# Two attentions' scores in fp32 on four 32-row slots of TensorE, in place of bf16 stacks

## The chip, the cores and the metric

The kernel runs on all 8 cores of one Trainium2 chip. Each core does two of the 16 sequences ("tiles" 0 and 1, 128 rows of 256 values each) on its own; nothing is exchanged. The metric is the device time in microseconds of the slowest core. All times of a trace below are from the profile of one execution, on its slowest core.

## The reference

Four residual steps on x of 16 x 128 x 256, with a context of 16 x 128 x 64:

```
x = x + xattn0(layernorm(x), ctx, ctx)    # A: 32 query heads of 8, 8 key/value heads, softmax
x = x + moe(layernorm(x), ...)            # B: top 2 of 8 experts (256-128-256, silu) + a shared one
x = x + xattn1(layernorm(x), ctx, ...)    # C: 16 heads of 16, q = x Wq, k and v = ctx Wkv, causal, Wout
x = x + bitffn(layernorm(x), w1, w2)      # D: 256-1024-256, int8 activations, ternary weights, gelu
```

In A the context itself is key and value: scores are `q . ctx / sqrt(8)`, so four query heads share one key head. In C keys and values are projections of the context. Everything is fp32 in the reference.

## The kernel before

The work is cut into named parts (A1, A2, ..., D4; `A2.1/0` is part A2, piece 1, tile 0). PROGRAMS lists for each engine, by hand, the order in which it walks its parts; an engine waits in that order. TensorE fills a PSUM buffer (`fill`, L276 on), another engine reads it. PSUM buffers come from two rings: four "small" of one bank and two "big" of two banks, and a fill waits for the reader of the ring's previous holder. FILL adds filler matmuls (ones times ones, 512 columns, L289) ahead of some parts; they have no result.

How a score is made in A. Products of bf16 are cheap on TensorE, fp32 is wanted, so each number is split in three bf16 pieces (value, rest, rest of the rest), and stacks of six pieces (48 rows for head size 8) give all needed cross products in one bf16 matmul. KS (L944 on) splits the keys and K1 transposes the stacks. A1h on ScalarE and A1l on VectorE split the normalised x into the query stack, A1 transposes it (16 transposes of 128x128 per tile), A2 computes scores with queries on the partitions (two row slots of 64), and VectorE's TENSOR_REDUCE (L1068) takes the negative maximum of eight heads at a time. POOL (two_parts, L837 and L838) writes that maximum as two bf16 columns into the query stack; A3 transposes the stack again; A4 computes the scores a second time, keys on the partitions, the maximum now being subtracted inside the product; ScalarE takes the exponential (L699), A5 multiplies with the values in four 32-column slots, the ones column giving the sum, A6 transposes back and VectorE divides and adds to x.

C is the same with 16 heads of 16 (stacks of 96 and 98 rows): K2 gives keys and values, K3 transposes key stacks, C2 is the query projection, C3 and C5 transpose query stacks without and with the maximum, C4 and C6 are the scores, each begun by a matmul of the mask (L558) and then one per head (L562), C7 the values, C8, C9, C10 the way back. B1 to B6 are the experts, fp32 products of 512 columns (L506); S1, S2, SA, SQ, SF make the ternary weights between them, on all engines; D1 to D4 are the last feed-forward. ScalarE's gelu (D2, L773) needs another function table than the exponential.

SP issues all loads in one queue: x of tile 0, context, x of tile 1, gate weights, the two 1 MB expert weights, then WkvT and the transposed context, w2T, f1T, WqT, WoutT, f2T.

Of the kernel before, what the change touches and what calls it, by code (L numbers as in the profile page):

```python
# [77 lines left out]

PROGRAMS = {
    "tensor": """
        K1/0 A1.0/0 A1.1/0 A2.0/0 A2.1/0 A3.0/0 A4.0/0 A2.2/0 A1.0/1 A3.1/0 A2.3/0 A1.1/1 A2.0/1 A3.2/0 A4.1/0 A3.3/0
        A2.1/1 A4.2/0 A3.0/1 A5.0/0 A4.3/0 A2.2/1 A3.1/1 K2/0 A2.3/1 A5.1/0 A4.0/1 A6.0/0 A4.1/1 A3.2/1 A6.1/0 K2/1
        A3.3/1 A4.2/1 A5.0/1 A4.3/1 K3.0/0 A6.0/1 B1/0 A5.1/1 B2/0 B3/0 A6.1/1 B5.0/0 B4/0 S1.0/0 B5.1/0 S1.1/0 B1/1  # L90
        B6.0/0 B5.2/0 B2/1 B6.1/0 B3/1 B5.0/1 B4/1 C1/0 B5.1/1 K3.1/0 C2/0 B6.0/1 B5.2/1 C3.0/0 C3.1/0 B6.1/1 C4.0/0
        K3.0/1 C4.1/0 K3.1/1 C1/1 C5.0/0 C2/1 C5.1/0 C6.0/0 S2/0 C6.1/0 C3.0/1 C3.1/1 C7.0/0 C4.0/1 C7.1/0 C4.1/1 C8/0
        C9/0 C5.0/1 C10/0 C5.1/1 C6.0/1 C6.1/1 C7.0/1 C7.1/1 D1/0 C8/1 D2.0/0 D2.1/0 C9/1 C10/1 D1/1 D2.0/1 D3.0/0
        D2.1/1 D3.1/0 D4/0 D3.0/1 D3.1/1 D4/1
        """,
    "scalar": """
        A1h/0 K1/0 A1h/1 A1.1/0 A3.0/0 A4.0/0 A1.0/1 A3.1/0 A1.1/1 A4.1/0 A3.3/0 A4.2/0 A4.3/0 A3.1/1 K2/0 A5.1/0 A4.0/1
        A4.1/1 K2/1 A4.2/1 A4.3/1 B1/0 S1.0/0 B2/0 S1.1/0 B3/0 B4/0 B5.0/0 B5.1/0 B1/1 S2.0/0 B5.2/0 B2/1 S2.1/0 B3/1
        B4/1 B5.1/1 C2/0 K3.1/0 B5.2/1 C3.1/0 K3.0/1 C1/1 C5.0/0 C2/1 C6.0/0 C6.1/0 C3.1/1 C7/0 C9/0 C6.0/1 C6.1/1 C7/1
        D1/0 C9/1 D2.0/0 D2.1/0 D1/1 D2.0/1 D2.1/1 D3.0/0 D3.1/0 D3.0/1  # L100
        """,
    "gpsimd": """
        A0/0 A0/1 Z2/0 A2.0/0 Z0/0 KV/0 A2.1/0 A2.2/0 A2.3/0 A2.0/1 A2.1/1 A2.2/1 A2.3/1 K3/0 B0/0 SA1/0 B0/1 K3/1
        SQ1.0/0 C0/0 SQ1.1/0 SQ1.2/0 SA2/0 Z1/0 SQ1.3/0 C0/1 C4.0/0 C4.1/0 SQ2.0/0 SQ2.1/0 SQ2.2/0 C4.0/1 SQ2.3/0 C4.1/1
        D0/0 D0/1
        """,
    "vector": """
        A0/0 Z/0 A0n/0 KS/0 A1l/0 A0/1 A1.0/0 A0n/1 A2.0/0 A2.1/0 A1l/1 A2.2/0 A2.3/0 A2.0/1 A3.2/0 A2.1/1 A3.0/1 A5.0/0
        A2.2/1 A2.3/1 K2/0 A6.0/0 A3.2/1 A6.1/0 A3.3/1 B0/0 K2/1 A5.0/1 B0n/0 K3.0/0 A5.1/1 A6.0/1 B2/0 B2s/0 A6.1/1
        B0/1 B3/0 B0n/1 S1.0/0 B4/0 S1.1/0 SF1.0/0 B2/1 B6/0 B2s/1 C0/0 C0n/0 B5.0/1 B3/1 C1/0 B4/1 C2/0 SF1.1/0 C3.0/0  # L110
        SF1.2/0 B6/1 C0/1 C4.0/0 C0n/1 C4.1/0 K3.1/1 SF1.3/0 C5.1/0 C2/1 S2/0 C3.0/1 SF2.0/0 C4.0/1 C8/0 C4.1/1 C5.0/1
        SF2.1/0 C10/0 C5.1/1 D0/0 D0m/0 D0n/0 SF2.2/0 SF2.3/0 C8/1 D2.0/0 D2.1/0 D2c.0/0 C10/1 D0/1 D0m/1 D2c.1/0 D0n/1
        D2d.0/0 D2d.1/0 D2.0/1 D2.1/1 D2c.0/1 D2c.1/1 D2d.0/1 D2d.1/1 D3.1/1 D4/0 D4/1
# [21 lines left out]
def ring_uses(which, size):

    at, order = {}, []
    for part, tile in PROGRAM["tensor"]:
        if part in PARTS and PARTS[part][0] == which:
            at[part, tile] = (len(order), order[-size] if len(order) >= size else None)  # L140
            order.append((part, tile))
# [1117 lines left out]
```

## Time and profile before

| | us |
|---|---|
| median of 3 runs | 109.34 |
| lowest, highest run | 109.3, 111.58 |
| the profiled execution, its time | 108.98 |
| its span on the slowest core | 107.2 |
| spans of the eight cores | 106.2 to 107.2 |

| engine | busy us | share of the span |
|---|---|---|
| TensorE, matmuls | 94.3 | 88% |
| TensorE, weight loads | 55.9 | 52% |
| VectorE | 84.7 | 79% |
| ScalarE | 55.1 | 51% |
| POOL | 37.5 | 35% |

The span is from the first to the last instruction on the slowest core; the device time lies 1.8 us over it in the profiled execution. A busy share counts an instruction from start to end, and matmuls overlap, so the net pace of TensorE is read from the distances between starts, not from their lengths. Of the matmul time 20.0 us are fillers.

### The profile page before, as it was taken

The numbers are of one execution on the slowest core, as the hardware profiler recorded it, in microseconds if no ns is written. First come the engines' busy times: TensorE is split into PE (matmuls) and PEld (weight loads), VectorE is DVE, ScalarE is ACT, GpSimd is POOL, SyncE is SP. The second block draws the span as 40 slices with busy tenths as digits, with TensorE's granted clock in tenths as the row PEclk, the third lists the DMA queues.
The fourth block names the chain that finished last, engine by engine and source line by source line (L and its number), as shares of the span: only waits on it lengthen the run. The fifth ranks groups of instructions, "written<-read, shape, count | busy, mean of one in ns | idle before, by whom it ended". The sixth has DMA issues, their size and how long they took to land.

```text
span 107.2 us, 1969 instructions; the slowest of 8 cores (106.2 to 107.2 us)
## 1 busy us (share of the span) xinstructions
PE 94.3 (88%) x704; PEld 55.9 (52%) x704; DVE 84.7 (79%) x203; ACT 55.1 (51%) x92; POOL 37.5 (35%) x78
## 2 busy tenths in 40 slices
PE   2999998999999399999999999799979899269970
PEld 1346564425454155795449887586745544034540
DVE  3894999988958996859677999588978866897961
ACT  5023789798987405874418635765206464016220
POOL 3207353125201743030899904529952000200000
PEclk9999999999999999999999999999999999985997
DMA  2659999999500000000000000000000000000002
GB/s 68 103 116 270 292 277 295 341 308 238 202 6 0 0 0 3 0 0 3 0 0 6 0 0 0 0 6 0 0 0 0 9 0 0 0 0 0 6 0 98
DMA packets 7946, 7.09 MB, mean 66 GB/s; under 512 B 960, under 2 KB 7872, under 8 KB 7936
## 3 DMA queue, kind: packets, MB, share of 16 engines
q1 hardware_dynamic: 7936, 6.96, 23.3%
q8 instruction: 6, 0.10, 0.4%
q14 instruction: 4, 0.03, 0.1%
HBM read 6.70 MB, written 0.26 MB: 65 GB/s over the span
## 4 chain that ended last, share of the span: by engine, by line
PE 63%; DVE 24%; ACT 5%; POOL 4%; issue 3%; POOLq 0%
PE small L289 10%; PE big L506 10%; PE small L536 7%; DVE neg_maxA L1068 4%; PE small L431 4%; PE small L487 4%; DVE neg_maxC L1073 3%; POOL query_stackC L837 2%; PE big L558 2%; PE small L622 2%; DVE route_c L1104 2%; PE big L562 2%; PE small L525 2%; ACT PA L699 2%; PE big L476 2%
## 5 line engine op out<-in xcount | busy, mean ns | idle before, releaser
L289 PE MATMUL small<-onesb 128*128 128x512 bf16 x68 | 20.0, 437 | 2.0 <-POOL identb L794 2.0
L699 ACT ACTIVATE PA<-big 128x1024 f32<-128x1024 f32 x12 | 12.1, 1030 | 5.9 <-PE big L562 4.8
L289 PEld LDWEIGHTS small<-onesb 128*128 128x128 bf16 x68 | 7.1, 110 | 10.3 <-issue 4.6
L722 ACT ACTIVATE tB<-big,route_half 128x128 f32<-128x128 f32 x16 | 4.6, 368 | 11.4 <-PE big L506 11.4
L1068 DVE TENSOR_REDUCE neg_maxA<-big 128x8 f32<-128x1024 f32 x8 | 9.6, 1221 | 0.8 <-PE big L457 0.7
L536 PE MATMUL small<-w2T,PA 128*128 128x256 f32 x36 | 8.6, 383 | 0.0
L506 PE MATMUL big<-w1T,xTB 128*128 128x512 f32 x16 | 7.6, 596 | 0.0
L506 PE MATMUL big<-w3T,xTB 128*128 128x512 f32 x16 | 7.5, 592 | 0.0
L536 PEld LDWEIGHTS small<-w2T,PA 128*128 128x128 f32 x36 | 6.6, 190 | 0.8
L874 POOL TENSOR_TENSOR f<-f,f_scales 128x512 f32<-128x512 f32 x4 | 5.2, 1313 | 4.3 <-DVE f_scales L1043 4.3
L879 POOL TENSOR_TENSOR f<-f,f_scales 128x512 f32<-128x512 f32 x4 | 5.5, 1385 | 3.1 <-DVE f_scales L1043 3.1
L665 ACT ACTIVATE PA<-small 128x512 f32<-128x512 f32 (+2 forms) x8 | 4.4, 558 | 3.5 <-PE small L630 2.5
L431 PE MATMUL small<-identb,query_stackC 128*98 128x128 bf16 x64 | 4.7, 221 | 1.2 <-POOL query_stackC L838 1.2
L665 ACT ACTIVATE QA<-small 128x512 bf16<-128x512 bf16 (+1 forms) x7 | 5.3, 781 | 0.7 <-PE small L467 0.7
L981 DVE COPY query_stackA<-small 98x1024 bf16<-98x1024 bf16 x5 | 3.4, 687 | 2.4 <-PE small L431 2.4
L431 PEld LDWEIGHTS small<-identb,query_stackC 128*98 128x98 bf16 x64 | 4.0, 124 | 2.2 <-POOL query_stackC L838 2.0
L506 PEld LDWEIGHTS big<-w3T,xTB 128*128 128x128 f32 x16 | 3.0, 190 | 3.8 <-issue 3.8
L1055 DVE SCALAR_TENSOR_TENSOR f1q<-f,f1q 128x512 bf16<-128x512 f32 x4 | 3.8, 952 | 1.5 <-POOL f L874 1.5
L837 POOL CAST query_stackA<-neg_maxA 128x8 bf16<-128x8 f32 x8 | 2.0, 245 | 8.4 <-DVE neg_maxA L1068 8.4
L1073 DVE TENSOR_REDUCE neg_maxC<-big 128x8 f32<-128x1024 f32 x4 | 4.8, 1209 | 0.0
L1125 DVE SCALAR_TENSOR_TENSOR tB<-big,route_c,tB 128x128 f32<-128x128 f32 x16 | 4.5, 344 | 0.1
L525 PE MATMUL small<-ident,tB 128*128 128x128 f32 x18 | 3.0, 274 | 1.7 <-DVE tB L1115 1.7
(196 smaller groups left out, 215.8 us busy)
## 6 DMA issues: line engine op xcount, KB each, us to landing
w1T<-in_w1T SPq DMA_DIRECT2D x1, 1024.0 KB, 8.5
w3T<-in_w3T SPq DMA_DIRECT2D x1, 1024.0 KB, 12.6
w2T<-in_w2T SPq DMA_DIRECT2D x1, 1024.0 KB, 9.0
f<-in_f1T SPq DMA_DIRECT2D x1, 1024.0 KB, 10.4
f<-in_f2T SPq DMA_DIRECT2D x1, 1024.0 KB, 10.3
x<-in_x SPq DMA_DIRECT2D x2, 128.0 KB, 3.0
WqT<-in_WqT SPq DMA_DIRECT2D x1, 256.0 KB, 9.6
WoutT<-in_WoutT SPq DMA_DIRECT2D x1, 256.0 KB, 7.8
```

The costliest lines, as they stand in the source:

```text
L289: nc.tensor.matmul(rings[which][b][:, 0:BANK], onesb[:], onesb[:].unsqueeze(1).broadcast_to([P, BANK // P, P]), start=True, stop=True)
L431: last = transpose(bf(ps)[0:KM1, i * P:(i + 1) * P], src[:, h0 + i, :], identb[:])
L506: last = mm(ps[:, o:o + n], xTB[u][:, c, :], w[c], start=(c == 0), stop=(c == DC - 1))
L525: last = transpose(ps[:, i * P:(i + 1) * P], hB[u][:, (e0 + i) * HID:(e0 + i + 1) * HID], ident[:])
L536: last = mm(ps[:, 0:D], hTB[u][:, e, :], w_2[:, e, :], start=(e == E), stop=(e == E - 1))
L665: op(dst, src, ACT.Copy).then_inc(S[name][s.tile], 1)
L699: op(dst[:, 8 * j:8 * (j + 1), :], ps[:].rearrange("p (h t) -> p h t", t=P), ACT.Exp, scale=scale).then_inc(S[name][s.tile], 1)
L722: ins = op(tB[u][:, (e0 + i) * HID:(e0 + i + 1) * HID], ps[:, i * HID:(i + 1) * HID], ACT.Tanh, scale=rt["half"][u][:, e0 + i:e0 + i + 1])
L874: g.tensor_tensor(w, w, f1s[:, j % 2 * BANK:(j % 2 + 1) * BANK], ALU.subtract).then_inc(S["f1_over"][0], 1)
L879: g.tensor_tensor(w, w, f2s[:].unsqueeze(1).broadcast_to([P, BANK // D, D]), ALU.subtract).then_inc(S["f2_over"][0], 1)
L1068: v.tensor_reduce(nm, ps[:].rearrange("p (h t) -> p h t", t=P), FREE, ALU.max, negate=True).then_inc(S["maxA"][u], 1)
L1073: v.tensor_reduce(nm, ps[:].rearrange("p (h t) -> p h t", t=P), FREE, ALU.max, negate=True).then_inc(S["maxC"][u], 1)
```

## The change

- Scores of A and C are products of fp32. No splits and no stacks: KS, A1h, A1l, K1, K3, C3, the bf16 steps of K2 and C2 and POOL's two_parts are gone.
- Heads lie in four slots of 32 rows (SLOT): in A a slot has 2 rows for the maximum of two key heads and 2 x 8 rows of data; in C 1 row for the maximum and 16 of data. Four matmuls of one group address four row slots and write to four PSUM banks ("quads" A2q, A4q, C4q, C6q), or two slots and two banks (A2, A4 of tile 0). In A a matmul has 256 columns, in C 128.
- A1 is four fp32 transposes per tile instead of 16 bf16 ones. A3 and C5 transpose the maxima alone (2 and 4 fp32 transposes), and VectorE adds them to the queries.
- Keys of A come from the host transposed, in slots, with zeros where a row belongs to the other key head of the pair (4 DMAs of 32 KB). Keys of C come out of K2 transposed (four matmuls of 128 columns with the slots' weights), values from a matmul of their own, K4. C2 gives queries transposed, in slots: eight products of 128 columns instead of two of 256. WqT grows from 256 to 512 KB.
- POOL sets the maximum's rows of KA by four selects at the start, ahead of its first root.
- The order of head groups in x (stream_order) changes, so A6 writes with other strides.
- PSUM is eight banks, and each part of TensorE's order names its bank (`@n`); a fill waits for the last readers of the banks it takes.
- All four orders and FILL are new. SP issues the four KA loads before x of tile 1, and WkT, WvT and the transposed context ahead of the gate and expert weights. On ScalarE D2/0 comes before C9/1, and on VectorE D2c.1/0 before C10/1; G calls gelu once on one column.

```diff
-        K1/0 A1.0/0 A1.1/0 A2.0/0 A2.1/0 A3.0/0 A4.0/0 A2.2/0 A1.0/1 A3.1/0 A2.3/0 A1.1/1 A2.0/1 A3.2/0 A4.1/0 A3.3/0
-        A2.1/1 A4.2/0 A3.0/1 A5.0/0 A4.3/0 A2.2/1 A3.1/1 K2/0 A2.3/1 A5.1/0 A4.0/1 A6.0/0 A4.1/1 A3.2/1 A6.1/0 K2/1
-        A3.3/1 A4.2/1 A5.0/1 A4.3/1 K3.0/0 A6.0/1 B1/0 A5.1/1 B2/0 B3/0 A6.1/1 B5.0/0 B4/0 S1.0/0 B5.1/0 S1.1/0 B1/1
...
+        A1/0@0 A2.0/0@0 A2.1/0@2 A2.2/0@6 K2/1@5 A2.3/0@0 A3.0/0@2 A4.0/0@2 A4.1/0@4 A1/1@6 A3.1/0@7 A2q.0/1@0 A4.2/0@6
+        A4.3/0@4 K4/0@1 A5.0/0@6 A3.0/1@5 A2q.1/1@0 A4q.0/1@4 A5.1/0@1 A3.1/1@4 A6.0/0@3 A4q.1/1@4 A6.1/0@3 K2/0@1
+        A5.0/1@3 A5.1/1@0 K4/1@6 B1/0@3 A6.0/1@5 A6.1/1@1 B2/0@7 B3/0@4 B1/1@3 B4/0@0 B5.0/0@6 B3/1@2 B5.1/0@0 B2/1@7
+        B5.2/0@6 B6.0/0@0 B6.1/0 B5.0/1@4 B4/1@6 C1/0@5 S1.0/0@4 C2/0@2 B5.1/1@1 S1.1/0@0 C4q/0@4 B5.2/1@2 B6.0/1@3
+        C5/0@0 B6.1/1 C6q/0@4 S2/0@2 C1/1@3 C7.0/0@4 C7.1/0 C2/1@6 C8/0@7 C4q/1@0 C9/0@7 C10/0@7 C5/1@4 C6q/1@4 C7.0/1@5
+        D1/0@1 C7.1/1 D2.0/0@1 D2.1/0@4 C8/1@7 C9/1@1 C10/1@4 D1/1@3 D2.0/1@4 D3.0/0@6 D2.1/1@0 D3.1/0@7 D4/0@3 D3.0/1@0
+        D3.1/1@7 D4/1@6
...
 FILL = """
-    K1/0:16 A1.0/0:3 A2.0/0:1 A3.0/0:8 A4.0/0:3 A6.0/1:1 C9/0:4 D1/0:2 C10/1:2 D1/1:16 D2.0/1:2 D4/0:9 D3.0/1:3
-    D3.1/1:2
+    A1/0:13 A2.0/0:1 A3.1/0:1 C1/1:2 C10/0:1 C9/1:5 C10/1:1 D1/1:16 D2.0/1:1 D4/0:9 D3.0/1:2 D3.1/1:1
...
+            def scoresA(s, u, i, banks):
+                pe.wait_ge(ka_in, 16 * 4)
+                pe.wait_ge(S["KA"][0], 1)
+                s.wait("QA")
+                for gg in range(2):
+                    for r, (ps, full) in banks:
+                        rows, o = slice(SLOT * r, SLOT * r + ROWS0), r % 2 * BANK + 2 * gg * P
+                        last = mm(ps[:, o:o + 2 * P], QA[u][rows, 2 * i + gg, :], KA[rows, :, u, :], start=True, stop=True)
+                        if gg and r % 2:
+                            last.then_inc(full, 1)
...
+            def A3(s, u, i):
+                ps, full = s.fill()
+                s.wait("maxA", 2 * i + 2)
+                for gg in range(2):
+                    last = transpose(ps[:, gg * P:(gg + 1) * P], nmA[u][:, 2 * i + gg, :], ident[:])
+                last.then_inc(full, 1)
...
+            def scores(banks, masked, left, right):
+                for r, (ps, _) in banks:
+                    b = r % 2
                     mm(ps[:, b * BANK:(b + 1) * BANK], identb[:], masked[:].unsqueeze(1).broadcast_to([P, 4, P]), start=True, stop=False)
+                for g in range(Q4):
+                    for r, (ps, full) in banks:
+                        rows, o = slice(SLOT * r, SLOT * r + ROWS1), r % 2 * BANK + g * P
+                        last = mm(ps[:, o:o + P], left[rows, g, :], right[rows, g, :], start=False, stop=(g == Q4 - 1))
+                        if g == Q4 - 1 and r % 2:
+                            last.then_inc(full, 1)
...
+            for r in range(4):
+                rows = slice(SLOT * r, SLOT * r + DIM0)
+                key = g.affine_select(out=KA[rows].rearrange("p b u t -> p b (u t)"),
+                                      in_=ones[rows, 0:1].unsqueeze(2).broadcast_to([DIM0, 2, TILES * P]),
+                                      compare_op=ALU.is_equal, fill=0.0, base=0, pattern=[[-1, 2], [0, TILES * P]], channel_multiplier=1)
...
+            def C5(s, u):
+                ps = s.read()
+                q = QC[u][:].rearrange("p g t -> p (g t)")
+                s.wait("QC")
+                v.tensor_tensor(q, ps[:], q, ALU.add).then_inc(S["QmC"][u], 1)
```

VectorE's new order around C and D, and ScalarE's:

```
vector: ... B5.0/0 B5.1/0 B2/1 B2s/1 B3/1 B6/0 C0/0 C0n/0 C1/0 B4/1 S1.0/0 S1.1/0 C4.0/0 C4.1/0 C5/0 SF1.0/0 B6/1 C0/1
        C0n/1 S2/0 SF1.1/0 C7/0 SF2.0/0 C8/0 SF1.2/0 SF1.3/0 C4.0/1 C4.1/1 C10/0 C5/1 D0/0 SF2.1/0 D0m/0 D0n/0 SF2.2/0
        SF2.3/0 D2.0/0 D2.1/0 C8/1 D2c.0/0 D2c.1/0 C10/1 D0/1 D0m/1 D0n/1 D2d.0/0 ...
scalar: ... C6.0/0 C6.1/0 C1/1 C2/1 C9/0 C6.0/1 C6.1/1 D1/0 C7/1 D2.0/0 D2.1/0 C9/1 D1/1 D2.0/1 D2.1/1 G/0 D3.0/0 D3.1/0
pool:   A0/0 A0/1 Z0/0 KV/0 Z1/0 B0/0 Z2/0 B0/1 SA1/0 C0/0 SQ1.0/0 SA2/0 SQ1.1/0 C0/1 SQ2.0/0 SQ1.2/0 SQ1.3/0 SQ2.1/0 ...
```

## Rows read from the trace of the kernel before

**Rows 1.** The page, part 1: busy us (share of the span) and instructions of each engine.

```profile
PE 94.3 (88%) x704; PEld 55.9 (52%) x704; DVE 84.7 (79%) x203; ACT 55.1 (51%) x92; POOL 37.5 (35%) x78
```

**Rows 2.** Busy time by stretch: stretch, us, busy (instructions) of each engine, clock, DMA.

```profile
8.00:30.80 22.80, 21.89 (x228) 11.16 (x226) 18.73 (x33) 18.25 (x27) 8.74 (x31) 1.00 0.91 262
30.80:37.50 6.70, 5.04 (x24) 2.84 (x20) 6.16 (x18) 4.64 (x10) 2.34 (x1) 1.00 0.00 0
37.50:63.20 25.70, 25.67 (x122) 17.47 (x123) 20.22 (x54) 13.33 (x28) 13.13 (x17) 1.00 0.00 1
63.20:84.70 21.50, 19.58 (x235) 13.67 (x233) 17.89 (x36) 10.07 (x14) 10.78 (x16) 1.00 0.01 2
84.70:94.50 9.80, 6.91 (x32) 3.40 (x32) 7.50 (x23) 3.17 (x5) 0.74 (x2) 1.00 0.00 0
94.50:107.20 12.70, 9.23 (x54) 5.02 (x54) 8.59 (x20) 3.21 (x6) 0.00 (x0) 0.82 0.07 22
```

**Rows 3.** The chain that ended last, TensorE's pieces: start us, us on the chain, what.

```profile
18.30 0.40 PE big L457 x8
...
21.32 0.91 PE small L426 x2
...
22.56 0.99 PE small L487 x8
...
42.19 0.44 PE small L525 x4
...
57.12 0.92 PE small L548 x4
...
69.41 0.43 PE big L558 x2
...
71.66 0.90 PE small L431 x16
...
75.23 0.45 PE big L562 x8
```

**Rows 4.** The same chain, pieces of the other engines.

```profile
34.44 2.32 DVE route_c L1104
...
67.18 1.23 POOL query_stackC L837
...
84.05 0.61 ACT OA L665
...
87.17 1.28 ACT L773
...
89.84 0.44 DVE x L1147
```

**Rows 5.** Timeline of weight loads and a matmul: start us, us, what, operands, shape, count.

```profile
18.29 0.23 PEld L457 LDWEIGHTS big<-KA,QA 48*128 48x128 bf16 x8 [0.23 <-DVE neg_maxA L1068]
...
46.03 0.53 PEld L506 LDWEIGHTS small<-sw1T_gateT,xTB 128*128 128x128 f32 x4
...
72.48 0.38 PEld L592 LDWEIGHTS small<-PA,VC 128*32 128x32 f32 x16
...
87.20 1.13 PE L610 MATMUL small<-WoutT,oTC 128*128 128x256 f32 x4
```

**Rows 6.** Timeline of the other engines and SP's queue.

```profile
1.98 6.10 PE L289 MATMUL small<-onesb 128*128 128x512 bf16 x16 [1.98 <-POOL identb L794]
...
1.19 0.29 POOL L792 TENSOR_SCALAR_AFFINE_SELECT ident<-ident 128x128 f32<-128x128 f32 x1 [0.25 <-POOL ident L791]
...
34.38 2.34 POOL L861 TENSOR_TENSOR f_sum<-f 128x1024 f32<-128x1024 f32 x1 [5.59 <-ACT f L657]
...
5.29 3.96 SPq L369 DMA_DIRECT2D WkvT<-in_WkvT  x1
```

**Rows 7.** VectorE: the chain's first maxima, and a group by line with shapes.

```profile
10.93 2.36 DVE neg_maxA L1068 x2
...
L1173 DVE SCALAR_TENSOR_TENSOR PA<-small,qscale,f_scales 128x512 f32<-128x512 f32 x4 | 2.9, 746 | 0.5 <-PE small L622 0.5
```

More of the change, by code:

```diff
@@ L106 @@
+        SQ2.2/0 SQ2.3/0 D0/0 D0/1
         """,
     "vector": """
[L108 to L111, printed above, removed]
@@ L114 @@
+        C7/0 SF2.0/0 C8/0 SF1.2/0 SF1.3/0 C4.0/1 C4.1/1 C10/0 C5/1 D0/0 SF2.1/0 D0m/0 D0n/0 SF2.2/0 SF2.3/0 D2.0/0
+        D2.1/0 C8/1 D2c.0/0 D2c.1/0 C10/1 D0/1 D0m/1 D0n/1 D2d.0/0 D2d.1/0 D2.0/1 D2.1/1 D2c.0/1 D2c.1/1 D2d.0/1 D2d.1/1
+        D3.0/1 D3.1/1 D4/0 D4/1
         """,
@@ L126, in parsed, with bank_uses @@
     for word in text.split():
-        part, _, tile = word.partition("/")
+        part, _, tile = word.partition("@")[0].partition("/")
         yield part, int(tile)
 PROGRAM = {engine: list(parsed(text)) for engine, text in PROGRAMS.items()}
+BANK_OF = {at: int(word.partition("@")[2]) for at, word in zip(PROGRAM["tensor"], PROGRAMS["tensor"].split()) if "@" in word}
 FILLERS = {(part, int(tile)): int(n) for part, tile, n in (word.replace(":", "/").split("/") for word in FILL.split())}
[L135 to L141, printed above, removed]
+def bank_uses():
+    at, first, last = {}, [0] * BANKS, [None] * BANKS
+    for name, tile in PROGRAM["tensor"]:
+        bank = BANK_OF.get((name, tile))
+        for part in QUADS.get(name, (name,)):
+            if part in PARTS:
+                held = range(bank, bank + 1 + PARTS[part][0])
+                first[bank] += 1
+                at[part, tile] = (bank, first[bank], sorted({last[b] for b in held if last[b] is not None}))
+                for b in held:
+                    last[b] = (part, tile)
+                bank += 2
     return at
 def build(nc, a, out, TILES):
-    uses = [ring_uses(w, size) for w, size in enumerate((SMALL_RING, BIG_RING))]
+    uses = bank_uses()
     with ExitStack() as ctx:
@@ L410, in turn @@
                 last.then_inc(full, 1)
-            def K1_(s, u):
-                ps, full = s.fill()
-                s.wait("KS")
-                for i in range(TILES * J0):
-                    last = transpose(bf(ps)[:, i * P:(i + 1) * P], KS[:, 2 * i:2 * i + 2, :].rearrange("p c w -> p (c w)"), identb[:])
-                last.then_inc(full, 1)
             def K2(s, u):
                 ps, full = s.fill()
-                pe.wait_ge(w_in["KV"], 16)
+                pe.wait_ge(w_in["KV"], 32)
@@ L434, in K3, with four_of @@
-            def K3(s, u, j):
-                s.wait("KSC")
-                turn_heads(s, KSC[u], j * H1 // 2)
-            def A1(s, u, j):
+                pe.wait_ge(w_in["KV"], 32)
+                pe.wait_ge(once["ctxT_in"], 16 * TILES)
+                mm(ps[:, 0:D], cT[u][0:L, :], w_v[:], start=True, stop=True).then_inc(full, 1)
+            def four_of(s, part, j):
+                pairs = [s.fill(f"{part}.{j + jj}") for jj in range(2)]
+                return [(r, pairs[r // 2]) for r in range(4)]
@@ new lines, in two_of, with A1 @@
+            def two_of(s, jj):
+                pair = s.fill()
+                return [(r, pair) for r in (2 * jj, 2 * jj + 1)]
+            def A1(s, u):
+                ps, full = s.fill()
+                s.wait("xn", 1)
+                for g in range(G0):
+                    last = transpose(ps[:, g * P:(g + 1) * P], XA[u][:, g].rearrange("p r w -> p (r w)"), ident[:])
+                last.then_inc(full, 1)
+            def scoresA(s, u, i, banks):
[8 more added lines that the diff above has]
+                            last.then_inc(full, 1)
@@ L566, in C4, with scoresC, scoresCT, C4q @@
+            def scoresC(s, u, banks):
+                pe.wait_ge(once["masks_set"], 2)
+                s.wait("KC")
+                s.wait("QC")
+                scores(banks, mask, QC[u], KC[u])
+            def scoresCT(s, u, banks):
+                s.wait("QmC")
+                scores(banks, maskT, KC[u], QC[u])
+            def C4q(s, u):
+                scoresC(s, u, four_of(s, "C4", 0))
             def C4(s, u, j):
+                scoresC(s, u, two_of(s, j))
+            def C5(s, u):
@@ L567, in C4 @@
                 ps, full = s.fill()
-                pe.wait_ge(once["masks_set"], 2)
-                s.wait(f"KC{j}")
-                s.wait(f"QC{j}")
-                scores(ps, mask, K1, QC[u], KC[u], j).then_inc(full, 1)
-            def C5(s, u, j):
-                s.wait("nmC", j + 1)
-                turn_heads(s, QSC[u], j * H1 // 2)
+                s.wait("maxC", 2)
+                for g in range(Q4):
+                    last = transpose(ps[:, g * P:(g + 1) * P], nmC[u][:, g, :], ident[:])
@@ L577, in C6, with C6q @@
+                last.then_inc(full, 1)
+            def C6q(s, u):
+                scoresCT(s, u, four_of(s, "C6", 0))
             def C6(s, u, j):
-                ps, full = s.fill()
-                s.wait(f"QmC{j}")
-                scores(ps, maskT, KM1, KC[u], QC[u], j).then_inc(full, 1)
+                scoresCT(s, u, two_of(s, j))
             def C7(s, u, j):
@@ L956, in rest_parts, with copied @@
[L956 to L966 removed]
+            def copied(s, dst, src, name):
+                v.tensor_copy(dst, src).then_inc(S[name][s.tile], 1)
```

416 lines of the change are left out of this document (164 added, 252 removed), and 14 rows, old and new, of tables (PARTS, S).

## The prediction

> **What bounds the kernel now.** First the page's busy shares [rows 1]: TensorE is busy 88% of the span and VectorE 79%, so neither is idle enough to be left out. A share over the whole span does not say which ends last, so next the busy times by stretch [rows 2]. The reader is to see four regimes. From 8 to 30.8 us (first attention, A) TensorE is busy 21.89 of 22.80 us and VectorE 18.73: both nearly full, the work hopping between them. From 37.5 to 63.2 (experts) TensorE is busy 25.67 of 25.70 us: it alone sets the time, and only its instructions count. From 63.2 to 84.7 (second attention, C) both are high but not full: a latency chain. From 84.7 on, a chain of short VectorE steps with fillers under it. The granted clock is 1.00, the level of 2.4 GHz, up to 94.5 and 0.82 on average behind it, so part of the last stretch ran at 1.2 GHz, after one in which TensorE was busy 6.91 of 9.80 us. Its order there is unchanged and its fillers nearly so; I leave that cost as it is. Last the chain that ended last, in order of time, used in two ways: its TensorE pieces are net prices of a part [rows 3], its other pieces show where TensorE did not set the pace [rows 4].
>
> **Prices on TensorE.** [rows 3] 16 bf16 transposes take 0.90 us, 0.056 each; 4 fp32 transposes 0.44. Two bf16 mask matmuls of 512 columns take 0.43, eight bf16 scores of 128 columns, full rows, 0.45. An fp32 product of 512 columns takes 0.46 per recorded half, so 0.91 for both; of 256 columns, 0.92 for two products (four records). The last two say that fp32 costs four times the bf16 columns: 512 columns are 0.215 in bf16 and 0.86 in fp32. The slots repay it: A5 makes four fp32 products of 512 columns in four 32-column slots in 0.99 where one after another would be 4 x 0.86 = 3.44. So four slots run side by side plus about 0.13 to start and drain. In row slots the trace has only two of 64: A2 has eight bf16 scores in 0.40, the start included, where one after another they are 8 x 0.056 = 0.45 and the drain.
>
> No row shows **four row slots** writing four whole banks at once. Bounds: none beyond two at a time (an fp32 quad of C or A is 32 x 0.053 = 1.7 us in its score part) and the full four (0.86). I take 0.86 + 0.1: the row nearest is A5's, same type and slot count, turned by 90 degrees. A half quad (two slots, used for the first tile of A) is 0.86 either way. The weights go with them: a full-width fp32 load stands every (0.53 - 0.19)/3 = 0.113 us, but loads in slots of the trace stand (0.38 - 0.11)/15 = 0.018 and (0.23 - 0.09)/7 = 0.020 us apart [rows 5]. These slots are narrow or bf16. A slot of this change has 18 rows, but 128 fp32 columns; I take side by side, and price the other case as a rival.
>
> The Trainium skill, in "TensorE: Matmul & The Clock Gate", section "LDWEIGHTS (loading the stationary operand)", says that a weight load's time goes by its columns, not by its rows, at 1.2 columns per ns; by that the 18 rows save nothing and a load is an estimated 107 ns, beside which the full-width loads of this trace, 0.113 apart [rows 5], agree. The same page, section "Measured speedup vs the span model", has 3.07 times for four row slots of 32 rows rather than 4; by that an estimate of a quad is 1.12 instead of 0.96 us and the sum some 1 us longer, which changes neither the sign nor the range.
>
> **Stage A, up to the first expert matmul (30.8 now).** Removed: KS, the bf16 splits A1h and A1l, K1, 32 transposes of A1 (1.8 us of TensorE), three 0.4 to 0.7 us VectorE steps per tile, POOL's two steps behind each of eight maxima. Kept: the eight reductions (2.36 for two [rows 7]) and eight exponentials. Added on TensorE: A2 and A4 of tile 0 are eight half quads, 8 x 0.86 = 6.9, of tile 1 four quads, 4 x 0.96 = 3.8, against 16 parts of 0.3 to 0.4 now, about 5.5 [rows 3]; A3 becomes 4 x 0.22 for 8 x 0.22 to 0.33; K4 is 2 x 0.43 beside an unchanged K2. The real work of A, fillers left out, is by these prices about 17.3 us now and 20.5 after; behind the first run of fillers (16 now, 13 after) another 15 stood and 2 are left. The head: 13 fillers instead of 16 (6.10 [rows 6]) end near 7.45, then A1 0.44, a 0.6 copy, A2.0 0.96: the first maximum starts at 9.5 instead of 10.9, 1.4 earlier. This is spent again. Going down the new TensorE order with each wait: A2.0 to A2.3 with K2/1 end at 12.9, A4.1/0 at 15.2, A2q.0/1 must wait for A3.1/0 (VectorE, 16.4) and ends 17.9, A5.0/0 ends 21.0, A2q.1/1 22.1, its maxima 24.6, A3.1/1 and its addition 25.3, A4q.1/1 26.3, two exponentials 28.3, A5.1/1 29.4. B1/0 stands behind A5.1/1 and K4/1, so it starts at 30.0 and B2/0 at 30.9. VectorE is idle some 2 us of this, so I take 0 for stage A, with -2 to +2.
> What could be late at the head: POOL makes four selects of 512 columns before it serves A0/0. One of 128 columns takes 0.29 [rows 6]; between 0.3 and 1.3 each they delay the first transpose from nothing (cover: the fillers to 7.45) to 1.4 us. Taken: 0.65, nothing. SP has seven more issues ahead of w1T; nine are out by 5.29, where its queue stalls 3.96 us at the tenth [rows 6], so 0.5 each: the experts' weights come about 4 us later, and are wanted at 31; cover enough.
>
> **Experts and C, from 30.8 to the last score matmul of tile 1 (75.7 now).** TensorE sets the pace, so count it. Removed: K3 three times and C3 four times and C5 of tile 0 twice, 9 x 0.45 = 4.1 (all in bf16). Added: C2 in slots is 8 products of 128 columns for 2 of 256, twice the columns, 2 x 0.9 = 1.8; C5/0 four fp32 transposes 0.44; three quads C4q/0, C6q/0, C4q/1, each 0.86 masks + 0.96 against 2 x 0.88 = 1.76, together 0.2. Net -1.7. Stalls that go: at 34.44 route_c took 2.32 us of a usual 0.2, just when POOL's sum ran (34.38, 2.34) [rows 4, 6], and TensorE stood 1.7 us for it; in the new order that sum comes only after S1.1, with tile 1's routing some 1 us off, so -1.7; POOL's cast at 67.18 (1.23 of a usual 0.25) held C5.1/0 for 0.6, gone with two_parts. What is late next: POOL now reaches SQ1.1 and so C0/1 later, xnC/1 comes at 65.8 and C1/1 waits 0.8 us, filled by two fillers. Sum: -1.7 - 1.7 - 0.6 + 0.8 = -3.2; the walk gives the end of C4q/1 at 72.2, -3.5. Taken: -3.4.
>
> **From there to the copy of OC/1 (84.66 now, 9.0 later [rows 4]).** New chain: two maxima 2.4, C5/1 0.44, its addition on 512 columns 0.75 (as D2's on 512 columns from PSUM [rows 7]), C6q/1 1.82 (both halves end together, so no early first exponential), two exponentials 2.06, C7.1 0.57, copy 0.61, handovers 0.4: 9.05. The saved POOL steps (1.5) and second copy pay for the quad's later first half. Taken: 0. C10/0 lies in it ahead of C5/1's addition, under C5/1's transposes. SF1.3, which stands ahead of C4.0/1 on VectorE and waits for POOL, I find done at 71.1, 1 us ahead: thin cover.
>
> **Tail.** Now ScalarE loads the gelu table (87.17, 1.28) behind oTC/1, VectorE waits in its maximum for the gelu, and C10/1's addition, whose matmuls end near 88.1 [rows 5], stands behind it until 89.84 [rows 4]: 5.2 us after the OC/1 copy. New order: D2/0 goes ahead of C9/1, so the load runs while C8/1 is normalised, and D2c.1/0 goes ahead of C10/1, so it no longer cuts into the scale chain of tile 1 (1.2 us). I find the addition 4.8 after the copy and yq/1 3.2 later instead of 4.7: -1.8, between 0 and -3. From D1/1 on (12.7 us [rows 2]) the order is as now; G/0 calls a function whose table is loaded, 0.2, hidden.
>
> **Sum**: 0 - 3.4 + 0 - 1.8 = -5.2 on a span of 107.2, so 102.0. The profiled execution itself is 108.98, 1.8 over its span; the median of the runs, 109.34, is 0.36 above it. 109.34 - 5.2 = 104.1, say 104.0 us.
>
> **Rivals.** (1) Slower: the loads of four row slots don't overlap. Each of 32 records of a C quad then costs 0.113, 3.6 us instead of 0.86, four times: +11; four A quads 1.8 instead of 0.86, half of it on the path: +2. 117 us. It decides from about 0.065 us per record on, where the loss passes the 5.2. For it: the 0.113 of full-width fp32 loads; against: 0.018 and 0.020 in slots [rows 5]. (2) No change: four row slots run two at a time, as far as the trace shows row slots at all. +0.86 on four C quads and +0.86 on two or three A quads that matter: +5, 109 us. (3) Better: A is not held by its order; the 1.4 of the head and 2 us of VectorE's idle time are kept, and fewer steps on VectorE (its 18.7 us in A fall to about 17) cut further stalls: 99.5 us. For it: VectorE's removed work of some 12 us over both stages; against: the TensorE sum of A, which grows. (4) The new order stalls elsewhere (POOL's late SQ1.3 ahead of the maxima, the selects at the head): +2 to 3, 106.5.
>
> **Numbers.** My forecast 0.42 (102 to 105.5), (3) 0.25, (4) 0.13, (2) 0.10, (1) 0.10. The range from 98 to 109 leaves out (1) and half of (2)'s spread: about 0.85. Its own range of the forecast: 101.5 to 106. 2% is about what a measurement of this kernel tells from no change, 107.2 to 111.5: faster 0.77, same 0.12, slower 0.11.
>
> **What would show it.** A quad: 16 records in A within 1.0 us net and 32 in C within 1.0; 1.7 says rival 2, 3.6 rival 1. First maximum at 9.5; first expert matmul at 30.9; experts stretch with no TensorE gap of 1.7 us; end of C4q/1 near 72; gelu table load ahead of C9/1's copy. Wrong if the first expert matmul is earlier than 29 or later than 33, or if a VectorE step stands waiting for POOL ahead of C4.0/1.

## The result, and the profile after

The changed kernel takes 119.94 us (median of four runs, 119.76 to 120.35) against 109.34 (median of four as well, 109.3 to 111.58). In some executions the cores of one die show a lower clock than those of the other; the ratio of the two kernels, 1.101 with an interval of 1.091 to 1.111, is formed without them. The change makes the kernel 10% slower; the forecast was 104.0.

The page of the changed kernel, its slowest core (7): busy times, and the slices of TensorE and of its granted clock (one slice is 2.95 us).

```profile
span 118.0 us, 1878 instructions; the slowest of 8 cores (110.3 to 118.0 us)
PE 105.1 (89%) x693; PEld 62.3 (53%) x693; DVE 75.9 (64%) x181; ACT 40.4 (34%) x70; POOL 31.4 (27%) x54
...
PE   3979799999999999999999999998837789998970
...
PEclk9999855555555599999999999999995556999996
```

Beside [rows 1], VectorE has lost 8.8 us of work, ScalarE 14.7 and POOL 6.1, as the change meant, and TensorE has gained 10.8 with eleven instructions fewer. Fewer instructions, each of them longer: the line to read next is the clock. For nine slices of the first attention, and again for some three near the end, it stands at 5, half of full speed (the 1.2 GHz level), while TensorE's own line stays at 9 in the first case.

The view of cores has the same on all of them (four shown):

```profile
core 0: 114.1 us, clock 0.865
...
core 2: 117.9 us, clock 0.838
...
core 4: 110.3 us, clock 0.907
...
core 7: 118.0 us, clock 0.833
die 0 (median of its cores): 114.1 us, clock 0.865
die 1 (median of its cores): 115.9 us, clock 0.858
```

All eight lose clock, and the lower the clock, the longer the span, by and large. Busy time by stretch, core 7, cut at the first expert matmul, at the end of C4q/1 and just behind the copy of OC/1, which ends at 98.08 (columns as in [rows 2]):

```profile
8.00:42.80 34.80, 33.60 (x212) 20.01 (x213) 17.46 (x31) 12.14 (x17) 4.21 (x17) 0.61 0.68 187
42.80:84.30 41.50, 40.98 (x298) 27.16 (x296) 29.61 (x82) 17.73 (x37) 18.18 (x17) 1.00 0.00 1
84.30:98.50 14.20, 9.72 (x88) 5.45 (x85) 9.33 (x20) 3.70 (x6) 3.92 (x4) 0.66 0.00 1
98.50:118.00 19.50, 14.93 (x85) 7.44 (x83) 15.83 (x41) 5.23 (x10) 0.74 (x2) 0.94 0.05 15
```

Against the steps of the forecast, with one experiment (the fifth below, both causes removed) beside it:

| us | before | forecast | changed kernel | both causes removed (core 1) |
|---|---|---|---|---|
| start to first expert matmul | 30.8 | 30.9 | 42.8 | 31.7 |
| to the end of C4q/1 (before: last score of tile 1) | 44.9 | 41.3 | 41.5 | 41.5 |
| to the end of the OC/1 copy | 9.0 | 9.0 | 13.7 | 9.5 |
| to the end | 22.5 | 20.8 | 19.9 | 20.3 |
| span | 107.2 | 102.0 | 118.0 | 103.0 |

So the 16 us of span between forecast and result lie, on this slowest core, in two stretches: 11.9 in A, at a mean clock of 0.61, and 4.7 behind C4q/1, at 0.66; the other two differ by +0.2 and -0.9. The middle stretch has a clock of 1.00 and came out as forecast. On the other cores the first expert matmul starts between 38.46 and 42.32, so the loss in A is 7.6 us at the least.

In A nothing waits for long; from 13.9 us on nearly everything on TensorE is twice as long as its price. The timeline of TensorE, changed kernel, core 7 (start, us, line, operands, shape, count, idle before):

```profile
14.03 2.20 PE L455 MATMUL pair<-QA,KA 18*128 18x256 f32 x16 [0.61 <-DVE QA L937]
...
18.06 2.09 PE L431 MATMUL pair<-KA,QA 18*128 18x256 f32 x16
19.93 2.09 PE L455 MATMUL pair<-QA,KA 18*128 18x256 f32 x16
21.95 1.22 PE L405 MATMUL pair<-WvT,ctxT 64*128 64x256 f32 x2
```

A quad was priced at 0.96 net. Here one starts at 18.06 and the next at 19.93: 1.87. By the list of signs ahead of the result, 1.7 would say rival 2 (two slots at a time). But the two records of L405, one product of 64 rows and 256 columns without slots, are stretched too: 1.22 here and 0.70 on a core at full clock (shown with the fifth experiment). What stretches them all is the clock, not the slots, and C at full clock (below) has its 32 records in 1.10.

Behind C4q/1, same kernel and core, VectorE and then TensorE:

```profile
82.58 3.41 DVE L986 SCALAR_TENSOR_TENSOR f1q<-f,f1q 128x512 bf16<-128x512 f32 x2
85.91 2.35 DVE L1007 TENSOR_REDUCE neg_maxC<-pair 128x8 f32<-128x1024 f32 x2
```

```profile
83.75 0.62 PE L546 MATMUL pair<-KC,QC 17*128 17x128 f32 x16
...
88.40 0.63 PE L571 MATMUL pair<-ident,neg_maxC 128*128 128x128 f32 x4 [1.93 <-DVE neg_maxC L1007]
89.91 1.86 PE L542 MATMUL pair<-maskT,identb 128*128 128x512 bf16 x4 [0.87 <-DVE QC L932]
91.70 2.09 PE L546 MATMUL pair<-QC,KC 17*128 17x128 f32 x32
```

C4q/1 ends at 84.37, but the maxima start at 85.91: VectorE is still in SF1.2 and SF1.3 (L986), which take 3.41 us for two where 0.68 each is usual. TensorE stands 1.93 us for the maxima, and then its masks take 1.86 and its scores 2.09, where core 4 of the same run, at full clock, has 1.02 and 1.17. POOL's timeline of the same time:

```profile
79.60 2.94 POOL L837 TENSOR_TENSOR f<-f,f_scales 128x512 f32<-128x512 f32 x2
82.50 4.61 POOL L842 TENSOR_TENSOR f<-f,f_scales 128x512 f32<-128x512 f32 x3
```

POOL had finished what SF1.3 waits for at 82.54, so SF1.3 did not wait for its data; the two steps were stretched while POOL's next ones ran. The Trainium skill, "SBUF — State Buffer", section "SBUF: two separate sides", says that a VectorE instruction with two SBUF inputs and a POOL instruction that reads SBUF take a shared port in turn, each for its whole length; the trace agrees, with 3.41 for the two beside POOL and 0.69 for one of the same line and shape where POOL has nothing to do (core 1 of the fifth experiment):

```profile
80.37 0.69 DVE L986 SCALAR_TENSOR_TENSOR f1q<-f,f1q 128x512 bf16<-128x512 f32 x1
```

### The profile page after: what moved, and what is told of

Read it like the earlier page. It is cut to its first block, busy times and chain, and to the rows that moved or that the text cites. A ratio compares the mean times of both kernels' runs of the same rounds, so it can differ in the third digit from the quotient of the medians.

```text
span 118.0 us, 1878 instructions; the slowest of 8 cores (110.3 to 118.0 us)
## 1 busy us (share of the span) xinstructions
PE 105.1 (89%) x693; PEld 62.3 (53%) x693; DVE 75.9 (64%) x181; ACT 40.4 (34%) x70; POOL 31.4 (27%) x54
## 2 busy tenths in 40 slices
DMA packets 8154, 7.55 MB, mean 64 GB/s; under 512 B 1040, under 2 KB 7760, under 8 KB 8144
## 4 chain that ended last, share of the span: by engine, by line
PE 65%; DVE 14%; POOL 12%; issue 4%; ACT 2%; POOLq 1%; DVEq 0%
PE pair L492 13%; PE pair L455 7%; PE pair L287 6%; PE pair L473 6%; PE pair L431 6%; POOL f L837 5%; PE pair L522 3%; PE pair L398 2%; PE pair L480 2%; POOL f_sum L829 2%; PE pair L590 2%; PE pair L446 2%; PE pair L546 2%; PE pair L542 2%; PE pair L405 2%
## 5 line engine op out<-in xcount | busy, mean ns | idle before, releaser
L680 ACT ACTIVATE PA<-pair 128x1024 f32<-128x1024 f32 x12 | 11.7, 1021 | 29.1 <-PE pair L455 14.8
L287 PE MATMUL pair<-onesb 128*128 128x512 bf16 x53 | 16.1, 439 | 3.2 <-POOL identb L771 2.0
L1001 DVE TENSOR_REDUCE neg_maxA<-pair 128x8 f32<-128x1024 f32 x8 | 9.5, 1217 | 3.7 <-PE pair L431 3.7
L455 PE MATMUL pair<-QA,KA 18*128 18x256 f32 x64 | 8.3, 653 | 0.6 <-DVE QA L937 0.6
L522 PE MATMUL pair<-w2T,PA 128*128 128x256 f32 x36 | 8.3, 379 | 0.0
L492 PE MATMUL pair<-w1T,xTB 128*128 128x512 f32 x16 | 7.5, 593 | 0.0
L492 PE MATMUL pair<-w3T,xTB 128*128 128x512 f32 x16 | 7.5, 592 | 0.0
L473 PE MATMUL pair<-PA,VA 128*32 128x512 f32 x32 | 7.5, 1061 | 0.0
L431 PE MATMUL pair<-KA,QA 18*128 18x256 f32 x64 | 7.3, 532 | 0.0
L522 PEld LDWEIGHTS pair<-w2T,PA 128*128 128x128 f32 x36 | 6.6, 190 | 0.8
```

The costliest lines, as they stand in the source:

```text
L287: nc.tensor.matmul(self.banks(part)[:, 0:BANK], onesb[:], onesb[:].unsqueeze(1).broadcast_to([P, BANK // P, P]), start=True, stop=True)
L431: last = mm(ps[:, o:o + 2 * P], QA[u][rows, 2 * i + gg, :], KA[rows, :, u, :], start=True, stop=True)
L455: last = mm(ps[:, o:o + 2 * P], KA[rows, ab, u, :], QA[u][rows, 2 * i:2 * i + 2, :], start=True, stop=True)
L473: last = mm(ps[SLOT * k:SLOT * (k + 1), :], VA[:, u, kv, :], PA[u][:, kv * G0:(kv + 1) * G0, :], start=True, stop=True)
L492: last = mm(ps[:, o:o + n], xTB[u][:, c, :], w[c], start=(c == 0), stop=(c == DC - 1))
L522: last = mm(ps[:, 0:D], hTB[u][:, e, :], w_2[:, e, :], start=(e == E), stop=(e == E - 1))
```

## The experiments

**Theories ahead of them.** For A: (T1) too few fillers, as 15 stood behind the first run of them and 2 are left, and the idle moments that they filled now bring the clock down; (T2) the score matmuls themselves bring it down, although they keep TensorE busy, because they address few rows (18 of the 32 of a slot). For C: late maxima leave TensorE idle and the clock falls in that gap.

**Fillers put back into A.** Thirteen more entries for fillers of full width among the parts of A. The four quads take each of theirs twice, so the trace has 17 more filler matmuls (70 for 53):

```diff
-    A1/0:13 A2.0/0:1 A3.1/0:1 C1/1:2 ...
+    A1/0:13 A2.0/0:2 A2.1/0:1 A2.2/0:1 A2.3/0:1 A4.0/0:2 A4.1/0:1 A3.1/0:1 A2q.0/1:1 A4.2/0:1 A4.3/0:1 A2q.1/1:1
+    A4q.0/1:1 A4q.1/1:1 C1/1:2 ...
```

> The changed kernel with 13 more filler matmuls of 512 columns spread over the parts of stage A, between the score parts (17 fillers fall with a quad counted twice). Theory T (the granted clock falls to the 1.2 GHz level in A because products on row slots of 18 rows, though TensorE is busy all the time, hold the clock less than full-array work): the clock stays at or near 1.00 in A, first expert matmul at 32 to 35 us instead of 42.8, span about 108 to 111. Rival R1 (the clock falls for a reason that fillers do not touch, for instance the load of all cores): clock as before, the fillers cost 17 x 0.43 = 7 us more, span about 124.

Measured: 131.68 us, spans 119.3 to 129.9. Busy time by stretch, core 5 and core 3:

```profile
8.00:31.00 23.00, 22.39 (x119) 12.36 (x117) 10.16 (x15) 5.15 (x7) 2.26 (x9) 0.70 0.87 233
```

```profile
8.00:31.00 23.00, 21.70 (x94) 11.88 (x92) 7.81 (x13) 3.74 (x5) 2.26 (x9) 0.57 0.93 269
31.00:42.00 11.00, 11.00 (x48) 4.96 (x48) 3.38 (x4) 2.44 (x3) 0.00 (x0) 0.50 0.06 19
```

T1 falls: TensorE is busier than before, and on core 3 it is busy for 11.00 of 11.00 us at a clock of 0.50. The expectation ahead of the run missed too: it had the full-width fillers hold the clock near 1.00. Its rival R1 (fillers do not touch the clock, span about 124) comes nearest, with spans on both sides of it. Over A the clock of three cores, core 5 among them, adds up to some 14 us at the lower level and that of two, core 3 among them, to some 37, against 17 to 27 in the changed kernel. So fillers among thin products do not hold the clock, and those that run at the lower level are paid double.

**All 32 rows of a slot addressed.** The same matmuls with the same columns; the slices of keys and queries reach to the slot's end, and the added rows hold zeros (for the keys of A the four loads bring them):

```diff
-  rows, o = slice(SLOT * r, SLOT * r + ROWS0), r % 2 * BANK + 2 * gg * P
+  rows, o = slice(SLOT * r, SLOT * r + SLOT), r % 2 * BANK + 2 * gg * P
...
-  rows, o = slice(SLOT * r, SLOT * r + ROWS1), r % 2 * BANK + g * P
+  rows, o = slice(SLOT * r, SLOT * r + SLOT), r % 2 * BANK + g * P
```

> The changed kernel with the score products addressing all 32 rows of a slot instead of 18 (A) or 17 (C); the added rows hold zeros on both sides, brought by the key loads and already there in the queries. Same number of matmuls and columns, so nothing changes at equal clock. If the number of addressed rows is what holds the clock (T, in its form by rows): clock in A clearly above 0.5 to 0.6, span 106 to 112. If rows do not count, or only rows with data that is not zero do: clock and span as in the changed kernel, 117 to 119.

Measured: 111.89 us (111.76, 112.01), spans 103.5 to 110.0. Cores 0 and 3 have a clock of 1.000 and a span of 103.5. Busy time by stretch on core 2, one of the two slowest, and the first expert matmul on core 0:

```profile
8.00:31.60 23.60, 21.01 (x200) 13.49 (x200) 16.82 (x29) 10.75 (x14) 3.04 (x12) 0.93 0.91 262
31.60:73.00 41.40, 40.89 (x277) 27.39 (x274) 28.37 (x82) 18.96 (x39) 17.37 (x21) 1.00 0.02 7
73.00:90.00 17.00, 12.51 (x121) 7.15 (x121) 11.67 (x21) 4.08 (x6) 5.89 (x6) 0.67 0.00 1
```

```profile
31.66 0.63 PE L492 MATMUL pair<-sw1T_gateT,xTB 128*128 128x136 f32 x4
```

31.66 to 33.52 over the eight cores instead of 38.46 to 42.84, with not one matmul less: T2 holds for A. A short fall is left there on cores 2 and 5 (0.93 above). The rest of the loss is behind C4q/1, where six of the eight cores still fall to the lower level.

**The old kernel without its fillers in A.**

```diff
-    K1/0:16 A1.0/0:3 A2.0/0:1 A3.0/0:8 A4.0/0:3 A6.0/1:1 C9/0:4 ...
+    K1/0:16 C9/0:4 ...
```

> The kernel before without its 16 fillers behind the first 16 in stage A; the bf16 stacks stay. Rival R2 (the missing fillers alone explain the fallen clock, the new products have no part in it): the clock falls in A here too, to the 1.2 GHz level for 10 us or more, span 113 to 120. Theory T: the full-width bf16 work of A holds the clock without them, clock 0.95 to 1.00 in A, span 106 to 108.

Measured: 110.75 against 109.21 for the kernel before on the same chip (one run each); seven cores have a mean clock of 0.968 over the span and of 0.93 from 8 to 31 us, one has 0.937. On that one the stretch from 8 to 31 us reads:

```profile
8.00:31.00 23.00, 19.97 (x189) 10.54 (x187) 18.23 (x32) 16.75 (x25) 8.74 (x31) 0.78 0.87 248
```

So R2 falls, and the expectation of T (0.95 to 1.00 in A, spans to 108) was a little too good. Leaving those 16 fillers out is not free, as I had it, but it costs 1.5 us, not 12. TensorE is less busy here (19.97 of 23.00) than in the changed kernel, and its clock is higher: the busy share does not say what the clock will be.

**Maxima first in C.** Only VectorE's order changes (rows as in the changed kernel): the POOL-fed steps go behind the maxima and C5/1.

```diff
- C7/0 SF2.0/0 C8/0 SF1.2/0 SF1.3/0 C4.0/1 C4.1/1 C10/0 C5/1 D0/0 SF2.1/0 D0m/0 D0n/0 SF2.2/0 SF2.3/0 D2.0/0
+ C7/0 C8/0 C4.0/1 C4.1/1 C10/0 C5/1 D0/0 SF1.2/0 D0m/0 D0n/0 SF1.3/0 SF2.0/0 SF2.1/0 SF2.2/0 SF2.3/0 D2.0/0
```

> The changed kernel with VectorE's order changed around the maxima of tile 1 in C: SF2.0, SF1.2 and SF1.3, which wait for POOL, go behind C5/1 instead of ahead of C4.0/1. Expected: C4.0/1 starts with the end of C4q/1's products instead of 1.7 us later, TensorE's idle stretch ahead of C5/1 is 1.9 us minus that or less of it, -1.5 to -2 us in the span of a core whose clock does not fall there. If that idle stretch is also what lets the clock fall in C on core 7 (masks and scores of C6q/1 took 3.9 instead of 1.9 us), the clock stays at 1.00 there and the span falls by 4 to 5 us, to 113 to 114. If the order only moves the wait to D1/0: no change, 117 to 119.

Measured: 116.38 us (one run), spans 107.5 to 114.1. VectorE's timeline on core 5 has the maxima starting with the end of C4q/1, after a wait for TensorE, and TensorE's gap ahead of C5/1 is 0.44:

```profile
79.92 2.36 DVE L1007 TENSOR_REDUCE neg_maxC<-pair 128x8 f32<-128x1024 f32 x2 [1.75 <-PE pair L546]
```

```profile
82.42 0.63 PE L571 MATMUL pair<-ident,neg_maxC 128*128 128x128 f32 x4 [0.44 <-DVE neg_maxC L1007]
```

No core's clock falls between C4q/1 and the last steps of the tail any more, with 17 rows in the slots as before; in A all eight still fall (first expert matmul at 36.37 to 42.90). To size the two parts of the loss in C, core 4 of the changed kernel helps: it has the same late maxima, TensorE stands 1.94 us, and its clock holds:

```profile
84.02 0.63 PE L571 MATMUL pair<-ident,neg_maxC 128*128 128x128 f32 x4 [1.94 <-DVE neg_maxC L1007]
```

```profile
84.70:94.50 9.80, 7.50 (x89) 4.15 (x90) 8.41 (x21) 5.74 (x8) 1.11 (x2) 1.00 0.01 2
```

There the OC/1 copy ends at 90.98, 11.0 after C4q/1's end (79.98), against 13.7 on core 7 and 9.5 with the maxima first. So about 1.5 of the 4.2 is the late start itself and 2.7 the clock. The 1.5 is partly given back, since the steps moved behind have to be done later: core 5 here and core 4 of the changed kernel, with nearly the same time at the lower level in A, differ by 0.7 us of span (109.6 and 110.3).

**Both edits.** 32 rows and maxima first.

> Both edits together on the changed kernel: score products address all 32 rows of their slots (the added ones zero), and the maxima of tile 1 in C go ahead of SF2.0, SF1.2 and SF1.3. If the two causes are separate (rows in A; in C VectorE's order and the idle stretch of TensorE it makes), the clock stays near 1.00 up to the end on most cores, spans 101 to 103.5, time 103 to 106, ratio to the kernel before 0.94 to 0.97. If they are one, no better than the first edit alone: 107 to 112.

Measured: 107.15 us (106.86 to 107.43), a ratio of 0.980 to the kernel before, interval 0.978 to 0.983. Seven cores have spans of 102.8 to 103.0, core 2 (clock 0.975) has 105.1. The spans are as expected, but the time is above its range (103 to 106): the slowest core sets it, and in each of the four runs one to three cores end near 105. Core 1, whose clock held throughout, by stretch:

```profile
7.30:31.60 24.30, 21.63 (x212) 13.65 (x213) 18.18 (x32) 11.74 (x17) 4.21 (x17) 1.00 0.91 259
31.60:73.10 41.50, 40.98 (x299) 27.18 (x296) 26.81 (x79) 17.78 (x37) 18.16 (x17) 1.00 0.02 7
73.10:82.70 9.60, 6.61 (x89) 3.91 (x85) 8.70 (x19) 3.31 (x5) 2.60 (x4) 1.00 0.01 2
82.70:103.00 20.30, 14.74 (x85) 7.14 (x83) 16.48 (x43) 5.65 (x10) 0.74 (x2) 1.00 0.04 13
```

The first line has the same 212 matmuls as that of the changed kernel; they are busy 21.63 us instead of 33.60. This version beats both kernels, the one before by 2%, and it gives the prices of a quad at full clock (same core, TensorE):

```profile
16.21 1.15 PE L431 MATMUL pair<-KA,QA 32*128 32x256 f32 x16
17.17 1.15 PE L455 MATMUL pair<-QA,KA 32*128 32x256 f32 x16
...
29.89 0.70 PE L405 MATMUL pair<-WvT,ctxT 64*128 64x256 f32 x2
...
72.01 1.17 PE L546 MATMUL pair<-KC,QC 32*128 32x128 f32 x32
73.11 0.44 PE L388 MATMUL pair<-ident,oC 128*128 128x128 f32 x2
```

**32 rows in A alone.** The same as the last, with C back at 17 rows.

```diff
-  rows, o = slice(SLOT * r, SLOT * r + SLOT), r % 2 * BANK + g * P
+  rows, o = slice(SLOT * r, SLOT * r + ROWS1), r % 2 * BANK + g * P
```

> As the run with both edits, but the products of C keep 17 rows per slot; only A addresses 32. If the rows matter in C too: the clock falls in C on some cores, spans 105 to 110 there. If in C only the idle stretch counted (with 17 rows the maxima-first kernel kept 1.00 there): as with both edits, 101 to 103.5 on cores whose clock holds in A.

Measured: 106.87 (one run), spans 102.8 to 105.2, clocks 0.975 to 1.000: no difference that one run can tell, and the clock of no core falls in C. C at this place can do with thin slots; between its quads stand masks, projections and transposes of full width. That these are the reason was not tried.

**Thin fillers in the old kernel.** The other way round: the bf16 kernel before, whose fillers now address 18 rows instead of 128, everywhere in the kernel. Number and columns of the matmuls are unchanged.

```diff
-  nc.tensor.matmul(rings[which][b][:, 0:BANK], onesb[:], onesb[:].unsqueeze(1).broadcast_to([P, BANK // P, P]), ...
+  nc.tensor.matmul(rings[which][b][:, 0:BANK], onesb[0:18], onesb[0:18].unsqueeze(1).broadcast_to([18, BANK // P, P]), ...
```

> The kernel before; its 72 filler matmuls read 18 of 128 rows, with the same 512 columns and the same length at equal clock. Their products have no result. Theory T (a matmul on few rows holds the clock less though TensorE is as busy): the clock rises later at the start, falls in A about where it fell without fillers, and falls earlier and longer around the fillers of D; span 112 to 118. If rows count only in the new score products (some other property of the slots): nothing changes, 106.5 to 107.5.

Measured: 122.01 (one run) against 109.29, so 12.7 us slower by the rows of matmuls that compute nothing; spans 117.2 to 120.2, at and above the upper end of what was expected. TensorE on core 4, this kernel and then the kernel before on the same core:

```profile
1.98 6.98 PE L289 MATMUL small<-onesb 18*128 18x512 bf16 x16 [1.98 <-POOL identb L794]
...
13.60 1.04 PE L457 MATMUL big<-KA,QA 48*128 48x128 bf16 x16
...
20.42 0.64 PE L457 MATMUL big<-KA,QA 48*128 48x128 bf16 x8
...
23.85 0.40 PE L457 MATMUL big<-KA,QA 48*128 48x128 bf16 x8
```

```profile
1.98 4.94 PE L289 MATMUL small<-onesb 128*128 128x512 bf16 x16 [1.98 <-POOL identb L794]
...
9.62 0.62 PE L457 MATMUL big<-KA,QA 48*128 48x128 bf16 x16 [0.21 <-DVE QA L981]
```

The full-width fillers end 2.04 us earlier and sixteen real scores behind them take 0.62; behind thin ones they take 1.04. Eight of them still take 0.64 at 20.42 and are at 0.40 only from 23.85 on: the clock did not fall again in A, as had been expected, it did not rise until then. Thus few rows matter in bf16 as in fp32, with no slots involved. One reading trap: by the record of the clock all of this stands at 1.00, since the record has no event before the first change. The lengths decide there, not the column. At the end, under the run of fillers behind D1/1, the record does show it:

```profile
98.00:120.00 22.00, 16.62 (x61) 6.32 (x58) 12.29 (x34) 3.21 (x6) 0.74 (x2) 0.52 0.04 13
```

**Can the rest be had?** In the version with both edits single cores still had a short stretch at the lower level near the head. First, five full-width fillers in A (A4.0/0:2, A1/1:1, K4/0:1, A5.1/0:1) on top of it:

> The kernel with both edits (32 rows, maxima first) and five more fillers where TensorE waits in A (two ahead of A4.0/0, one each ahead of A1/1, K4/0 and A5.1/0). With both edits one core of eight still ran 3.4 us at the lower clock near 10 us and ended at 105.1, the others at 102.9. If the fillers lie in the waits and hold the clock there: all cores 102.5 to 103.5, time 105.0 to 105.7, ratio 0.960 to 0.967. If they don't hold it: 107 as with both edits. If they delay the scores: all cores 104 or more.

Measured: 108.42 (107.68 to 108.62), ratio 0.993, interval 0.991 to 0.995, above both times that had been expected. In the profiled execution core 1 still falls (0.984, span 105.7), and cores whose clock is 1.000 end at 103.5 to 104.0 instead of 102.8: the fillers cost about 1 us and do not buy it back. Then, on top of that, VectorE's order between the two: SF2.0 and SF1.2 ahead of the maxima again, SF1.3 behind them, and SF2.3 behind C8/1.

> As the run before, and VectorE's five remaining sign steps spread so that D2/0 and C8/1 are served 0.9 us earlier: SF2.0 and SF1.2 go back into VectorE's waits ahead of C8/0 and of C4.0/1, SF2.3 behind C8/1. Expected 0.5 to 1 us less than the run with the fillers alone. If SF1.2 is stretched by POOL's own step, as two such steps were in the changed kernel (3.4 us for both), the maxima start later and the gain is gone or turned round.

Measured: 107.74 (107.54 to 108.09), ratio 0.987, interval 0.985 to 0.990: 0.7 better than the last, as expected, and no better than the version with both edits alone (0.980).

## Why the prediction was wrong

**The step that failed is the price list of A.** Every TensorE duration of that stage was taken from rows at the 2.4 GHz level [rows 3] and summed as if the new matmuls would find that level too; taking the rows of a score from 48 or 50 down to 18 was costed at nothing, and "+2" was the upper bound. In the run the clock fell to the other level behind the first half quads, at 11.7 us on core 4 and 13.9 on core 7, and came back at 32.2 and 41.2: on core 7 33.60 us of matmul time where the same 212 matmuls take 21.63. The first expert matmul came 11.9 late there (42.8 for 30.9). 11.2 of it go with 32 rows in the slots (31.66), so they are the clock; the other 0.8 is the walk. The thin fillers show the same cause the other way round, in the old kernel (+12.7 over the whole of it). The prediction looked at the clock once, in the tail [rows 2], and put that cost down as unchanged. No rival held this mechanism, so none priced the result: rival 1 came out near the measured time (117) and is false all the same.

**"Taken: 0" from C4q/1 to the copy of OC/1** failed by 4.7. Rival 4 had the cause in part (VectorE's POOL-fed steps ahead of the maxima, "thin cover", +2 to 3). The timing of POOL was right: its product was done 1.8 us ahead of C4q/1's end. Mis-sized were the two steps that use it, 1.7 each beside a working POOL instead of 0.68, although [rows 4] has the same stretch, a route_c of 2.32. That made the maxima 1.5 late; and what followed the gap ran at the lower level, +2.7, of which the prediction knew nothing. The remaining 0.5 is in the walk itself (9.5 at full clock).

**Removed fillers of A, costed at nothing:** this step was 1.5 us wrong by the run of the old kernel without them, within the -2 to +2 given for the stage.

**What came as forecast.** Four row slots do run side by side, with their weight loads: at full clock an A quad takes 0.96 (17.17 - 16.21; forecast 0.96), a C quad's 32 records 1.10 (73.11 - 72.01; forecast 0.96), where one after another would be 3.44 by [rows 3] (4 x 0.86). The C quad is thus 0.14 dearer than I had it. Rivals 1 and 2 are false. The Trainium skill, "TensorE: Matmul & The Clock Gate", section "Measured speedup vs the span model", has 3.07 times for four row slots, measured with 512 columns. The C quad, with 128 columns, comes to 3.44 / 1.10 = 3.1 and agrees; the A quad, with 256, comes to 3.6 and is above it. The four selects on POOL took 2.66 us, 0.66 each (taken: 0.65). The middle stretch is 41.5 (41.3), with route_c back at 0.17. In the tail the gelu table is loaded at 82.70, straight behind the OC/1 copy and ahead of tile 1's last steps, and the addition of C10/1 stands 4.8 behind the copy, as forecast (core 1, both edits, ScalarE and VectorE):

```profile
82.08 0.60 ACT L663 ACTIVATE OA<-pair 128x512 f32<-128x512 f32 x1 [0.25 <-PE pair L590]
82.70 1.28 ACT L746 ACT_TABLE_LOAD   x1
```

```profile
87.54 0.42 DVE L1081 TENSOR_TENSOR x<-pair,x 128x256 f32<-128x256 f32 x1 [0.24 <-PE pair L608]
```

Rival 3 (a better A) is false: at full clock A ends at 31.7, not at 28. With the clock held, the change with both edits is worth 3.7 us of span where I had 5.2: cores whose clock is 1.000 throughout end at 106.6 in the kernel before and at 102.8 to 103.0 with both edits. Between the slowest cores of the two profiled executions, 107.2 and 105.1, only 2.1 are left.

**What stays open.** That zeros in the added rows suffice is shown; whether other contents would do the same, how many rows are enough and whether the place of the rows matters was not tried. The full-width fillers among thin quads did not hold the clock, and on two cores the low stretch was 10 us longer than on any core without them; why is not known. Why the cores of one run differ (110.3 to 118.0) is not known either, but the traces show something that goes with it: how early the clock rose at the start, read from the start of the first transposes behind the first fillers (6.30 to 7.55). In the profiled executions of the five versions with 32 rows in A, eight of the nine cores at which they start at 7.28 or later fall near the head, and none of the other 31 does. Behind C4q/1, with the late maxima, the three cores that keep their clock (core 4 of the changed kernel, cores 0 and 3 of the first 32-row run) have them at 6.30 to 6.33, and the 13 that fall at 6.61 or later. The two go together in these few executions; no run shows one as the cause of the other. That the gap of 1.9 us started the fall in C is shown only in so far as it is absent on all cores without the gap; these three cores had the gap and did not fall.
